# Preparation of a cross-attention kernel: x normalised in three parts, key weights loaded as whole rows

**Profile.** The page is one execution under the profiler, slowest core; times in us unless marked ns, Lnnn a source line. Parts: engine busy times, 40 slices in busy tenths (PEclk is TensorE's granted clock), DMA queues, the critical chain, the costliest instruction groups (busy, mean ns, idle before and its releaser), DMA issues. The chain is left out here.

```text
span 1390.6 us, 65278 instructions
## 1 busy us (share of the span) xinstructions
PE 1344.3 (97%) x29884; PEld 913.0 (66%) x29887; DVE 856.2 (62%) x1414; ACT 715.6 (51%) x1086; POOL 511.6 (37%) x674
## 2 busy tenths in 40 slices
PE   4899999999999999999999999999999898999999
PEld 2536676767667676666767666676667677456558
DVE  6577666666666666666666666666666644611532
ACT  2536666655666566666666666666665543211014
POOL 2344444444444444444444444444444222100000
PEclk9999999999999999999999999999999999999999
DMA  7333333333333333333333333333331404700441
GB/s 135 67 68 70 70 70 70 71 75 76 75 75 71 71 72 70 75 78 75 84 79 71 70 70 70 70 70 70 70 70 48 115 3 121 193 0 0 128 127 54
DMA packets 250385, 104.85 MB, mean 75 GB/s; under 512 B 210240, under 2 KB 241792, under 8 KB 250112
## 3 DMA queue, kind: packets, MB, share of 16 engines
q1 hardware_dynamic: 241642, 95.90, 30.6%
q10 hardware_dynamic: 8470, 4.78, 1.4%
HBM read 95.73 MB, written 4.91 MB: 72 GB/s over the span
## 5 line engine op out<-in xcount | busy, mean ns | idle before, releaser
L786 ACT ACTIVATE a_pt<-score 128x896 f32<-128x896 f32 x384 | 352.4, 918 | 255.9 <-PE score L540 133.8
L540 PE MATMUL score<-a_q_max,a_kT 32*128 32x112 f32 x6144 | 440.5, 281 | 2.6 <-ACT a_pt L786 2.6
L521 PE MATMUL wide<-a_kT,a_q_cur 32*112 32x512 f32 (+1 forms) x1536 | 416.8, 619 | 6.8 <-ACT a_pt L786 6.0
L999 DVE TENSOR_REDUCE a_m_part<-wide 112x2 f32<-112x1024 f32 x256 | 312.6, 1221 | 175.5 <-PE wide L521 171.2
L540 PEld LDWEIGHTS score<-a_q_max,a_kT 32*128 32x128 f32 x6144 | 372.5, 186 | 5.5 <-ACT a_pt L786 3.5
L874 POOL TENSOR_TENSOR a_sq<-kc 128x512 f32<-128x512 f32 x192 | 217.9, 1135 | 351.0 <-ACT kc L800 282.5
L595 PE MATMUL acc<-a_pt,a_v 128*32 128x56 f32 x12288 | 232.3, 216 | 2.1 <-issue 1.5
L521 PEld LDWEIGHTS wide<-a_kT,a_q_cur 32*112 32x112 f32 x1536 | 105.3, 170 | 178.8 <-issue 149.3
L1001 DVE TENSOR_REDUCE a_m_part<-wide 112x2 f32<-112x920 f32 x128 | 142.6, 1114 | 124.1 <-PE wide L530 124.1
L595 PEld LDWEIGHTS acc<-a_pt,a_v 128*32 128x32 f32 x12288 | 174.6, 110 | 45.8 <-issue 2.3
L497 PE MATMUL key<-wv,a_yT 128*32 128x256 f32 x3008 | 200.9, 379 | 0.0
(11 more groups left out here) (243 smaller groups left out, 1576.9 us busy)
## 6 DMA issues: line engine op xcount, KB each, us to landing
a_r_wide<-a_r_rows SPq DMA_DIRECT2D x256, 175.8 KB
y<-in_ctx_dram SPq DMA_DIRECT2D x126, 184.0 KB
w_up<-in_Wg_dram SPq DMA_DIRECT2D x12, 352.0 KB, 6.5
w_up<-in_Wu_dram SPq DMA_DIRECT2D x12, 352.0 KB, 7.6
w_down<-in_Wd_dram SPq DMA_DIRECT2D x12, 352.0 KB
a_r_rows<-a_r SPq DMA_DIRECT2D x96, 23.2 KB, 1.7
y<-in_ctx_dram SPq DMA_DIRECT2D x126, 1.5 KB
y<-in_ctx_dram SPq DMA_DIRECT2D x126, 2.0 KB
```

Source lines behind the costliest of these rows:

```text
L521: m = pe.matmul(ps[0:PR, j % 2, 0:w], q_cur[n.par][r, g, :], kT[n.par][g][r, c * BANK:c * BANK + w], start=True, stop=True)
L540: m = pe.matmul(score[:, j % 2, k * PR:(k + 1) * PR], kT[it.par][g][r, t * 128:(t + 1) * 128], q_max[g][r, 0, :], start=True, stop=(t < KT ...
L786: act.activation(pt[e % 2][:].rearrange("p j k q -> p j (k q)"), score[:, :, 0:4 * PR], ACT.Exp).then_inc(probs_done, 1)
L999: ins = dve.tensor_reduce(m_part[g][0:PR, pairs, c], ps[0:PR], AX.X, ALU.max)
```

**Starting point.**

| | us |
|---|---|
| median of 3 runs | 1393.76 (1390.97 to 1398.75) |
| the profiled execution | 1392.53 |
| its span in the trace | 1390.6 |
| TensorE busy, of the span | 1344.3 (97%) |
| VectorE | 856.2 (62%) |
| ScalarE | 715.6 (51%) |
| GpSimd | 511.6 (37%) |
| TensorE busy from 0 to 10 / 10 to 20 / 20 to 30 us | 0.00 / 3.72 / 7.94 |

**Task.**

```python
def _ln(t, w, b):                      # eps 1e-6, over the 16 dims of a head
    m = jnp.mean(t, axis=-1, keepdims=True); v = jnp.var(t, axis=-1, keepdims=True)
    return (t - m) * jax.lax.rsqrt(v + EPS) * w + b

# x: (32, 56, 256), y = ctx_1024: (32, 1500, 128); H = 16 heads of HD = 16, DCA = 16
xn = _layernorm(x)
kv_dca = (y[:, -16:] @ Wkv_dca + bkv_dca).reshape(b, 16, 2, H, HD)
k_dca = _ln(kv_dca[:, :, 0], kn_dca_w, kn_dca_b); v_dca = kv_dca[:, :, 1]
q = _ln((xn @ Wq + bq).reshape(b, 56, H, HD), qn_w, qn_b)
kv = jnp.concatenate([y[:, :-16] @ Wk + bk, y[:, :-16] @ Wv + bv], axis=-1).reshape(b, 1484, H, 2 * HD)
k = _ln(kv[..., :HD], kn_w, kn_b); v = kv[..., HD:]
x = x + (attn(q, k, v) + attn(q, k_dca, v_dca)) @ Wo + bo
x = x + ffn(_layernorm(x))             # shared expert and 32 routed experts, top 4
```

**Modification.** Wk and Wv are loaded as whole rows into a tile that is free at that time, and GpSimd copies the 16-column pieces of each head to the key weights and to the value weights (`halves_split`); before, four transfers fetched the pieces. The order of the loads on both queues is another: on SyncE's queue the table, the second part of x and the two key biases stand behind the first blocks of y; the third part of x is issued by ScalarE after it has taken the root of the first part. The key biases have a semaphore of their own. The statistics, the root and the norms of x are worked out for tiles 0 to 3, 4 to 7 and 8 to 13 apart, the second after `query_weights` and the third in step 2 of the loop; norms of the pairs 4, 5 and 6 stand in steps 2, 3 and 4.

```diff
--- before.py
+++ after.py
@@ -254,6 +254,7 @@
         self.bq = weights[:, 2 * D:3 * D].rearrange("p (h d) -> p h d", d=HD)
         self.means = weights[:, 3 * D:3 * D + 3 * H].rearrange("p (k h) -> p k h", h=H)
         self.wk_in = [kT[0][0][:, 0:D], kT[0][0][:, D:2 * D]]
+        self.kv_in = [kT[0][1][:, k * D:(k + 1) * D] for k in range(2)]
         self.wkT = kT[0][0][:, 2 * D:4 * D]
         self.xnT = sh.qt[:, G:2 * G]
         self.q_mat = sb("q_mat", [128, 2, 128])
@@ -366,7 +367,7 @@
         all_done = sem("all_done")
 
         x_loaded = [sem(f"x_loaded{i}") for i in range(3)]
-        keys_loaded, queries_loaded, values_loaded = sem("keys_loaded"), sem("queries_loaded"), sem("values_loaded")
+        keys_loaded, queries_loaded = sem("keys_loaded"), sem("queries_loaded")
         chain_done = sem("chain_done")
         x_var, x_ln, x_r0, x_normed = sem("x_var"), sem("x_ln"), sem("x_r0"), sem("x_normed")
         w_turned, w_copied, w_based = sem("w_turned"), sem("w_copied"), sem("w_based")
@@ -375,12 +376,14 @@
         q_squared, q_var, q_ln, q_r0 = sem("q_squared"), sem("q_var"), sem("q_ln"), sem("q_r0")
         q_rstd, q_normed = sem("q_rstd"), sem("q_normed")
         v_zeroed = sem("v_zeroed")
+        halves_loaded, halves_split = sem("halves_loaded"), sem("halves_split")
+        bias_loaded, values_loaded = sem("bias_loaded"), sem("values_loaded")
         e_projected, e_var, e_ln, e_r0 = sem("e_projected"), sem("e_var"), sem("e_ln"), sem("e_r0")
 
         block = ctx.enter_context(nc.Block())
         D_RING, K_RING = WideRing(2), KeyRing(1)
-        X_LOADS = ((0, 4), (4, 9), (9, NT))
-        N_KEYS_LOADED, N_QUERIES_LOADED, N_VALUES_LOADED = 7, 4, 3
+        X_LOADS = ((0, 4), (4, 8), (8, NT))
+        N_KEYS_LOADED, N_HALVES_LOADED, N_QUERIES_LOADED = 3, 2, 4
         FIRST_KEYS = (((-3, 0, 0), (-3, 0, 1)), ((-3, 0, 2), (-3, 1, 0)), ((-2, 1, 1), (-2, 1, 2)), (), (),
                       ((-2, 0, 0),), ((-2, 0, 1),), ((-2, 0, 2),), ((-2, 1, 0),), ())
         VAR_STEP, PRODUCT_STEP = 4, 8
@@ -394,6 +397,8 @@
 
         def early_ps(k):
             return wide[early_slot(k)][:].rearrange("p j c -> p (j c)")
+
+        x_rows = a["x"].rearrange("b s d -> (b s) d").rearrange("(n p) d -> p n d", p=128)
 
         def wait_unit(engine, unit, p):
             engine.wait_ge(q_full, qp.number(unit, p) + 1)
@@ -423,22 +428,18 @@
                         rows = r_rows[8 * g + 2 * j:8 * g + 2 * j + 2].unsqueeze(0).broadcast_to([15, 2, SK])
                         sp.dma_start(r_wide[g][32 * j + 2:32 * j + 32], rows).then_inc(r_loaded[g], 16)
 
-            def half(dst, name, k, part):
-                return sp.dma_start(dst[:, k * 128:(k + 1) * 128].rearrange("p (h d) -> p h d", d=HD),
-                                    a[name].rearrange("k (h a d) -> k a h d", a=2, d=HD)[:, part])
-
             sp.dma_start(ident[:], a["ident"]).then_inc(keys_loaded, 16)
+            for k, name in enumerate(("Wk", "Wv")):
+                sp.dma_start(qp.kv_in[k], a[name]).then_inc(halves_loaded, 16)
+            sp.dma_start(qp.wk_in[1], a["Wkv_dca"][:, 0:D]).then_inc(keys_loaded, 16)
+            sp.wait_ge(zeroed, 1)
+            sh.load_y(sp, a, 0, range(2))
             sp.dma_start(sh.tab[:], sh.table).then_inc(keys_loaded, 16)
-            for k, name in enumerate(("Wk", "Wv")):
-                half(qp.wk_in[0], name, k, 0).then_inc(keys_loaded, 16)
-            sp.dma_start(qp.wk_in[1], a["Wkv_dca"][:, 0:D]).then_inc(keys_loaded, 16)
+            for n0, n1 in X_LOADS[1:2]:
+                sp.dma_start(qp.x[:, n0:n1], x_rows[:, n0:n1]).then_inc(x_loaded[1], 16)
             for k, name in enumerate(("bk_rows", "bk_dca_rows")):
                 sp.dma_start(qp.bk_cols[:, k, :], a[name][0, :].rearrange("(g p) -> p g", p=128),
-                             allow_slow_non_contiguous=True).then_inc(keys_loaded, 16)
-            sp.wait_ge(zeroed, 1)
-            sh.load_y(sp, a, 0, range(2))
-            for k, name in enumerate(("Wk", "Wv")):
-                half(sh.wv[0], name, k, 1).then_inc(values_loaded, 16)
+                             allow_slow_non_contiguous=True).then_inc(bias_loaded, 16)
             sp.dma_start(sh.wv[1][:], a["Wkv_dca"][:, D:2 * D]).then_inc(values_loaded, 16)
             for b in range(-3, B - 2):
                 if b + 4 < B:
@@ -604,12 +605,14 @@
 
             def key_weights():
                 pe.wait_ge(keys_loaded, 16 * N_KEYS_LOADED)
+                pe.wait_ge(halves_split, 2)
                 for k in range(2 * G):
                     m = pe.transpose(key[:, k * 128:(k + 1) * 128], qp.wk_in[k // G][:, (k % G) * 128:(k % G + 1) * 128], ident[:])
                 m.then_inc(w_turned, 1)
                 pe.wait_ge(w_copied, 1)
                 for k in range(2 * G):
                     pe.matmul(wide[0][:, 0, k * 128:(k + 1) * 128], qp.wkT[:, k * 128:(k + 1) * 128], sh.part("rot"), start=True, stop=True)
+                pe.wait_ge(bias_loaded, 2 * 16)
                 m = pe.matmul(key[:, 0:2 * G], sh.part("rot"), qp.bk_cols[:].rearrange("p k g -> p (k g)"), start=True, stop=True)
                 m.then_inc(w_turned, 1)
                 pe.wait_ge(w_based, 2)
@@ -714,7 +717,8 @@
             for bank in range(qp.BANKS):
                 pe.wait_ge(q_free[bank], qp.uses(bank))
             pe.wait_ge(b_copied, 1)
-            pe.wait_ge(values_loaded, 16 * N_VALUES_LOADED)
+            pe.wait_ge(values_loaded, 16)
+            pe.wait_ge(halves_split, 4)
             for b in range(-1, B):
                 iteration(At(b), early=b < B - 3, keys=b < B - 2, scores=b < B - 1, context=b >= 0, before=b >= 1)
             pv(At(B - 1), 11)
@@ -722,25 +726,31 @@
 
         @block.scalar
         def _(act):
-            x_rows = a["x"].rearrange("b s d -> (b s) d").rearrange("(n p) d -> p n d", p=128)
-            for i, (n0, n1) in enumerate(X_LOADS):
-                act.dma_start(qp.x[:, n0:n1], x_rows[:, n0:n1]).then_inc(x_loaded[i], 16)
-                if i == 0:
-                    act.wait_ge(zeroed, 1)
-                    sh.load_y(act, a, 0, range(2, 4))
+            def load_x(i):
+                rows = slice(*X_LOADS[i])
+                act.dma_start(qp.x[:, rows], x_rows[:, rows]).then_inc(x_loaded[i], 16)
+
+            load_x(0)
+            act.preload_act_table_set("natural_log_exp_and_others")
+            act.wait_ge(zeroed, 1)
+            sh.load_y(act, a, 0, range(2, 4))
             act.dma_start(qp.wq, a["Wq"].rearrange("(c k) (h d) -> k c h d", k=128, d=HD)).then_inc(queries_loaded, 16)
+            act.dma_start(qp.ln_cols[:, 0:6], a["ln_cols"]).then_inc(queries_loaded, 16)
             act.dma_start(qp.bq.rearrange("p h d -> p (h d)"), a["bq_rows"]).then_inc(queries_loaded, 16)
-            act.dma_start(qp.ln_cols[:, 0:6], a["ln_cols"]).then_inc(queries_loaded, 16)
             act.dma_start(qp.bv_cols[:], a["bv_cols"]).then_inc(queries_loaded, 16)
-            act.preload_act_table_set("natural_log_exp_and_others")
+
+            def rstd_x(i):
+                rows = slice(*X_LOADS[i])
+                act.wait_ge(x_var, i + 1)
+                act.activation(qp.rstd_x[:, rows], qp.var_x[:, rows], ACT.Ln).then_inc(x_ln, 1)
+                act.wait_ge(x_ln, i + 1)
+                act.activation(qp.rstd_x[:, rows], qp.rstd_x[:, rows], ACT.Exp, scale=-0.5).then_inc(x_r0, 1)
 
             def key_weights():
+                rstd_x(0)
+                load_x(2)
                 act.wait_ge(w_turned, 1)
                 act.activation(qp.wkT, key[:], ACT.Copy).then_inc(w_copied, 1)
-                act.wait_ge(x_var, 1)
-                act.activation(qp.rstd_x[:], qp.var_x[:], ACT.Ln).then_inc(x_ln, 1)
-                act.wait_ge(x_ln, 1)
-                act.activation(qp.rstd_x[:], qp.rstd_x[:], ACT.Exp, scale=-0.5).then_inc(x_r0, 1)
                 act.wait_ge(w_turned, 2)
                 act.activation(sh.wk[:].rearrange("p k g c -> p (k g c)"), wide[0][:, 0], ACT.Copy).then_inc(w_based, 1)
                 act.activation(sh.k_bias[:].rearrange("p k g -> p (k g)"), key[:, 0:2 * G], ACT.Identity,
@@ -756,6 +766,8 @@
                     act.activation(qp.xnT[:, :, qp.tokens(s)], ps.rearrange("p (g t) -> p g t", g=G), ACT.Copy).then_inc(free, 1)
                 for b, g, c in FIRST_KEYS[s][0:1]:
                     ev_k(At(b), g, c)
+                if s in (1, 2):
+                    rstd_x(s)
                 if qp.has(s - 3):
                     ps, free = take_bank("M1", s - 3)
                     act.activation(sh.qt[:, G:2 * G, qp.tokens(s - 3)], ps.rearrange("p (g t) -> p g t", g=G), ACT.Copy).then_inc(free, 1)
@@ -966,6 +978,11 @@
                 for g in range(G):
                     pool.memset(kT[i][g][:, MAIN:KP], 0.0)
                     pool.memset(k_dca[i][g][:], 0.0).then_inc(zeroed, 1)
+            pool.wait_ge(halves_loaded, 16 * N_HALVES_LOADED)
```

(36 more changed lines are left out.)

**After the run.** Change in run time: +0.33%.

| | before | after |
|---|---|---|
| median of 20 runs each, us | 1393.68 (1390.73 to 1398.75) | 1398.05 (1395.12 to 1401.02) |
| ratio after / before | | 1.0033, 95% interval 1.0025 to 1.0042 |
| the profiled execution: time, span | 1392.53, 1390.6 | 1400.01, 1398.0 |
| first score product in the trace, us | 76.61 | 84.02 |
| from there to the end of the span | 1313.99 | 1313.98 |

A forecast was written before the change was run, and what follows sets the result against it. TensorE was taken as idle at the head and the limit later, so preparation shifts reach the end nearly whole. About -2.4 us at the head + 2.2 in the loop = -0.2 us gave 1393.5 us, between 1389 and 1398.

The forecast's parts named there:

- That TensorE idles at the head and limits later, so that a shift passes through: Whole kernel: TensorE idle before 13 us, later busy 99.77 of 100 us, so a preparation shift reaches the end nearly whole.
- The first key product 2.4 us earlier, at about 19.6 us: Head, TensorE: y turned sooner, keys hardly sooner; first key product at about 19.6 instead of 22.04 us.
- The first bias addition near 30 us: VectorE, loop: second part's root waits for ScalarE behind a key eviction; addition near 30 instead of 31.15 us.
- The third part's new work of 5.1 us ahead of the second addition, which comes near 39: VectorE, loop: statistics 2.1, norms 1.0, aggregation, root and Newton steps 2 us; addition near 39 instead of 36.28 us.
- The sum, 2.4 us won at the head against 2.2 us of lateness in the loop: Whole kernel: about -2.4 + 2.2 = -0.2 us, giving 1393.5 us.
- That waits take up part of the loop's lateness: Loop's chain: runs 2 to 3 us late, with part taken up by waits.
- The way to slower: Biases and table land late, nothing won at the head, whole 5.1 us paid: 1398.9 us; chance of slower 0.03.
- The way to faster: The loop absorbs the moved work and the head's gain stays: 1390 us; chance of faster by over 0.5% 0.06.

**Why the prediction was wrong.**

The main cause of the measured outcome, 1398.05 us against 1393.68 and 0.05 us above the forecast range of 1389 to 1398: the second part's root stands on ScalarE behind three key evictions, and the third part's statistics, with the wait for its root, stand on VectorE ahead of the second pair's bias addition. With the second and third roots and the third part's statistics taken earlier, ahead of both bias additions, and all else left as changed, the kernel took 1391.94 us, a ratio of 0.9998 (0.9985 to 1.0010) to the kernel before. The norm of pair 4 stayed where the change put it, ahead of that addition, and cost nothing there.

- **That TensorE idles at the head and limits later, so that a shift passes through:** held in the main. From the first score product to the end it was 1313.99 us before and 1313.98 after in the profiled executions. That they agree so closely is in part chance: in the profiled executions of the six other kernels it was 1312.47 to 1316.53 us.
- **The first key product 2.4 us earlier, at about 19.6 us:** half. It came at 20.83, 1.21 us earlier. The forecast let TensorE start at 13.00 as before; it started at 14.34, for want of the table, and the product with the biases came 1.69 us late (18.36 against 16.67), 1.34 of it by that start and 0.35 by the biases themselves. The direction, that the keys gain little from an earlier y, was right.
- **The first bias addition near 30 us:** it came at 32.06. That the second part's root waits behind a key eviction was seen, but it stands behind three; ScalarE took it at 29.09, with its input ready since 20.64. VectorE was idle for 8.92 us, and the head's gain was gone. With that root alone moved ahead of the evictions, the addition came at 29.87.
- **The third part's new work of 5.1 us ahead of the second addition, which comes near 39:** the mechanism was right, the place 40.83. The new work ahead of it, from 36.26 to 40.83, was 4.57 us; from the first addition to the second it was 8.77 us instead of 5.13, a net of 3.64. The rest of the miss is the later first addition, 32.06 instead of 30.
- **The sum, 2.4 us won at the head against 2.2 us of lateness in the loop:** this is the step that failed. The forecast second addition, near 39 against 36.28, was already counted from the place it had before, with the head's gain in it. Taking 2.4 us off again counted that gain twice. Without that, the same reasoning gives 2 to 3 us slower; measured were 4.4 us in the medians, 7.4 in the profiled executions.
- **That waits take up part of the loop's lateness:** the opposite. On ScalarE the square of the second pair stands ahead of the scaled copy of the first, so the late addition held back the first product with the query matrix at once: TensorE waited 4.68 us, and the product came 4.54 us late (43.69 against 39.15). The forecast followed VectorE's chain and left out the order of ScalarE's program.
- **The clock was left out of the forecast.** During that wait the granted clock fell from 1.00 to 0.50, and from that product to the third bias addition it was 6.36 us instead of 3.72. With four matmuls put into the wait the clock stayed at 1.00 and it was 3.72 us again. In the profiled executions the clock is 2.64 of the 7.41 us at the first score product. The Trainium skill says in "TensorE: Matmul & The Clock Gate" (Part 1: The HAM clock gate) that a TensorE that has idled is throttled to half rate and that activity releases it. The traces agree: 0.50 behind the wait of 4.68 us, 1.00 where matmuls filled it.
- **The way to slower, 1398.9 us, by late biases and table, nothing won at the head, and the whole of the third part's work:** the time was close by luck. The table was 1.34 us late and the third part's work was there, but 1.21 us were won at the first key product, and the sum had neither the wait of TensorE nor the clock. The range ended at 1398, below this way's own time. The way to faster, 1390 us, is not its own sum either: 1393.76 less the head's 2.4 us is 1391.4.

The two halves of the change each lose by themselves. With the loads alone the kernel took 1398.13 us, since the second part of x is then taken at 18.14 instead of 12.78 us and the undivided norm waits for it; with the norm in three parts alone 1400.80 us, by the same wait of 4.68 us ahead of the first product with the query matrix as with the whole change. The dividing of the norm takes up what the loads cost, and its place in the loop brings a loss of its own.

What stays open is how much of the clock's fall is in the median. The two profiled executions lie 7.4 us apart, the medians 4.4, and with matmuls in the wait the median was 1399.06 us, of four runs between 1395.09 and 1401.63. The mean granted clock of a whole execution has a median of 0.991 over the 20 of after and of 0.994 over 20 of the kernel before, which fits a fall in most executions of after. What it costs in their time stays unseparated: in the traces of all eight kernels the clock also falls between 1160 and 1200 us, by amounts that differ. Nor do the medians tell the two places apart: with the third part's statistics alone moved the kernel took 1397.36 us, with the second root alone moved 1397.92, though the first score product came 2.55 and 3.30 us earlier.

**What to carry to other kernels.**

Work that is put into a loop to take it off the head must be placed by the order of every engine's program, not only of the engine that does it: an addition that came 4.55 us late on VectorE stopped TensorE, as ScalarE had a step that needed it ahead of one that TensorE needed. An idle stretch of the same engine is the place to look for first; here 8.92 us stood empty just ahead of the loop, and the 2.7 us of statistics fitted in. When shifts are summed, each has to be counted from the same point: an event placed on the new time axis already holds all that was won ahead of it.

**What the runs showed of the hardware that was not expected.**

A single wait on TensorE of 3.23 to 4.68 us, in four kernels, brought a granted clock of 0.50 each time, and waits of 0.92 to 1.24 us at the same place, in four others, left it at 1.00. After the change TensorE ran again from 43.69 us on, and the stretch from 48 to 49 us still reads 0.50.

The granted clock of the rows is not the whole story at the head. It reads 1.00 from the first instruction on, yet the first key products take about twice as long as later ones of the same form. The timeline of after:

```profile
23.57 1.93 PE L485 MATMUL key<-a_yT,wk 128*32 128x512 f32 x8 [0.81 <-ACT kc L812]
...
30.30 1.06 PE L485 MATMUL key<-a_yT,wk 128*32 128x512 f32 x8
```

Where the rows first show the shorter time differs between executions: the same form still took 1.94 us at 24.78 in the kernel before, and already 1.07 us at 24.30 with all statistics and roots ahead of the loop. A part of that kernel's head start, its first addition at 29.17 us against 29.87 with the second root alone moved, may be this and not its order. In the stretches behind 38 us the durations and the clock rows agree.

Whether whole rows load faster than pieces is not shown, though it looks so at first. From the view of the DMA issues of after, 0 to 60 us (out<-in, queue, count, KB each, median us from issue to landing):

```profile
a_kT<-in_Wk_dram SPq DMA_DIRECT2D x1, 128.0 KB, 4.7
a_kT<-in_Wv_dram SPq DMA_DIRECT2D x1, 128.0 KB, 5.7
```

And from that of before, where Wk and Wv come in pieces of 16 numbers (64 bytes) and Wkv_dca in rows of 1 KB:

```profile
a_kT<-in_Wkv_dca_dram SPq DMA_DIRECT2D x1, 128.0 KB, 7.5
...
a_kT<-in_Wk_dram SPq DMA_DIRECT2D x1, 64.0 KB, 7.0
a_kT<-in_Wv_dram SPq DMA_DIRECT2D x1, 64.0 KB, 7.1
wv<-in_Wk_dram SPq DMA_DIRECT2D x1, 64.0 KB, 3.2
wv<-in_Wv_dram SPq DMA_DIRECT2D x1, 64.0 KB, 3.1
```

The key halves took 7.0 and 7.1 us, twice the bytes in rows of 1 KB 4.7 and 5.7. But the value halves, pieces of the same size issued at 17.03 and 17.62 us instead of 1.65 and 2.38, took 3.2 and 3.1, and rows of 1 KB issued at 3.38 behind the key halves took 7.5. So pieces of one size took 7.1 or 3.1 us by when they were issued, a larger difference than that between pieces and rows. The Trainium skill has 512 bytes as the smallest transfer at line rate, in "DMA: Bandwidth & Descriptors" (Specifications). No run here shows it. GpSimd's sorting cost 0.5 us per pair of copies, and the copies of the key weights started at 7.35 us, well ahead of the 14.34 us at which the key weights were first used.
